# Filling the maxima stacks of heads 0 to 2 in two parts: q and k rows in the middle of a group, relative rows at its end

## The edit

`place_m` is split. `place_m_qk` issues the q rows and the k rows, `place_m_rel` the two sets of relative rows. For heads 0 to 2, `place_m_qk` is issued `MQ_AFTER` units behind the unit of the head's `place_max`, that is at units 21, 23, 28 in groups 0 and 3 of a round, 21, 25, 29 in groups 1 and 4, and 20, 23, 29 in groups 2 and 5. `place_m_rel` stays at units 28, 29 and 30. Head 3 keeps all four at the start of the next group. The number of DMAs and their sizes are as before.

```diff
+MQ_AFTER = (6, 1, 1)
...
-            def place_m(j):
+            def place_m_qk(j):
 
                 sp.dma_start(qm[0:HD, j, :].bitcast(F32), qk_a[j:GC:HPG, :]).then_inc(m_placed[j], 16)
                 sp.dma_start(km[0:HD, j, :].bitcast(F32), qk_a[GC + j:P:HPG, :]).then_inc(m_placed[j], 16)
+            def place_m_rel(j):
+
                 sp.dma_start(qm[M_W:M_W + W, j, :].bitcast(F32), rel_a[0][j:P:HPG, :]).then_inc(m_placed[j], 16)
                 sp.dma_start(qm[M_H:M_H + H, j, :].bitcast(F32), rel_a[1][j:P:HPG, :]).then_inc(m_placed[j], 16)
...
                     group, p = i * GPR + s, (s + 1) % 2
-                    place_m(HPG - 1)
+                    place_m_qk(HPG - 1)
+                    place_m_rel(HPG - 1)
...
                                 place_max(turned, p, BODY_NO[s, ("turn", turned)], i)
+                        for turned in range(HPG - 1):
+                            if u == PLACE_AT[s][turned] + MQ_AFTER[turned]:
+                                sp.wait_ge(qka_ready, group + 3)
+                                place_m_qk(turned)
                         if u == M_AT[0]:
                             sp.wait_ge(rel_a_ready, 2 * (group + 3))
                         if u in M_AT:
-                            place_m(M_AT.index(u))
+                            place_m_rel(M_AT.index(u))
```

More of the change, by code:

```diff
@@ L350, in _ @@
             for j in range(HPG):
-                place_m(j)
+                place_m_qk(j)
+                place_m_rel(j)
             for j in range(HPG):
```

## The program it belongs to

```python
attn = jnp.einsum('bqd,bkd->bqk', q, k) * scale          # 96 heads of 1024 x 1024 per layer
attn = attn.reshape(b * NH, h, w, h, w) + rel_h[..., :, None] + rel_w[..., None, :]
attn = jax.nn.softmax(attn.reshape(b * NH, h * w, h * w), axis=-1)
out = (attn @ v)  ...  @ proj_w + proj_b
x = x + layer(group_norm(x))                             # twice
```

## Baseline

| | |
|---|---|
| time, median of 3 runs (lowest, highest) | 4171.06 us (4166.14, 4177.03) |
| the profiled execution: its time, its span | 4173.79 us, 4172.1 us |
| busy, TensorE matmul / VectorE / ScalarE / GpSimd | 3737.8 / 2663.0 / 1888.4 / 832.0 us |
| share of the span, in the same order | 90% / 64% / 45% / 20% |
| DMA: bytes moved, mean rate | 492.31 MB, 118 GB/s |
| mean granted TensorE clock, share of full speed | 0.957 |

### One profiled run, no edit

The page is one execution under the profiler, slowest core; times in us unless marked ns, Lnnn a source line. Parts: engine busy times, 40 slices in busy tenths (PEclk is TensorE's granted clock), DMA queues, the critical chain, the costliest instruction groups (busy, mean ns, idle before and its releaser), DMA issues.

```text
span 4172.1 us, 79316 instructions
## 1 busy us (share of the span) xinstructions
PE 3737.8 (90%) x24532; PEld 1929.6 (46%) x24532; DVE 2663.0 (64%) x4612; ACT 1888.4 (45%) x3423; POOL 832.0 (20%) x396
## 2 busy tenths in 40 slices
PE   3899999989989998999989999899999989899898
PEld 2444445445444444445445444444444444444444
DVE  4666666666666666666666656666666666666565
ACT  0244444444444444444444444445444444444443
POOL 3221121212211221122112211221121112211121
PEclk7799999999999999999999999999999999999999
DMA  5344443455344444543444344445534444355343
GB/s 136 86 110 124 131 119 102 120 135 126 92 133 127 109 111 122 140 108 106 127 125 122 98 132 126 110 106 133 139 102 113 129 124 116 104 137 124 97 116 103
DMA packets 201852, 492.31 MB, mean 118 GB/s; under 512 B 61028, under 2 KB 102020, under 8 KB 191588
## 3 DMA queue, kind: packets, MB, share of 16 engines
q10 hardware_dynamic: 116012, 329.75, 31.0%
q1 hardware_dynamic: 85376, 156.84, 14.0%
HBM read 202.86 MB, written 193.97 MB: 95 GB/s over the span
## 4 chain that ended last, share of the span: by engine, by line
PE 60%; DVE 8%; DMA 8%; issue 6%; ACT 5%; POOL 4%; ACTq 4%; SPq 3%; POOLq 0%; DVEq 0%
PE ps_u L1023 14%; PE ps_m L987 14%; PE ps_s L1013 11%; PE ps_m L978 9%; DVE mx L758 6%; PE ps_m L941 4%; DMA qs<-d_h 4%; ACT probs L653 3%; PE ps_m L1042 2%; DMA qm<-rel_a 2%; PE ps_m L950 2%; POOL qx L472 2%; POOL rel_b L470 2%; ACTq L553 2%; DMA rsum<-rec_b 1%
## 5 line engine op out<-in xcount | busy, mean ns | idle before, releaser
L758 DVE TENSOR_REDUCE mx<-ps_m 128x1 f32<-128x512 f32 x3136 | 2005.8, 684 | 1192.7 <-PE ps_m L987 1183.9
L653 ACT ACTIVATE probs<-ps_s 128x512 f32<-128x512 f32 x3072 | 1684.4, 599 | 1423.9 <-PE ps_s L1013 1010.0
L1013 PE MATMUL ps_s<-qs,ks 128*128 128x512 f32 x3072 | 1296.5, 457 | 175.1 <-ACT probs L653 92.3
L987 PE MATMUL ps_m<-km,qm 80*128 80x512 f32 x3136 | 1235.1, 447 | 102.6 <-ACT rel_b L535 31.7
L1013 PEld LDWEIGHTS ps_s<-qs,ks 128*128 128x128 f32 x3072 | 572.3, 193 | 815.8 <-ACT probs L653 440.7
L1023 PE MATMUL ps_u<-probs,vv 128*32 128x512 f32 x6176 | 855.9, 628 | 27.1 <-DVE att L855 26.2
L987 PEld LDWEIGHTS ps_m<-km,qm 80*128 80x128 f32 x3136 | 588.2, 196 | 623.8 <-DVE mx L758 229.5
L978 PE MATMUL ps_m<-qx,tab 128*128 128x32 bf16 x9600 | 458.5, 206 | 39.2 <-POOL qx L472 34.3
L978 PEld LDWEIGHTS ps_m<-qx,tab 128*128 128x128 bf16 x9600 | 407.3, 105 | 153.6 <-issue 92.6
L470 POOL TENSOR_TENSOR rel_b<-qk,qx 64x1024 f32<-64x1024 f32 x50 | 121.4, 2428 | 1675.8 <-DVE qx L741 1675.8
L483 POOL TENSOR_TENSOR rel_a<-rel_b,zero 128x1024 fp32r<-128x1024 f32 x100 | 189.3, 1893 | 988.8 <-ACT rel_b L535 988.8
(11 more groups left out here) (86 smaller groups left out, 1259.4 us busy)
## 6 DMA issues: line engine op xcount, KB each, us to landing
qm<-rel_a SPq DMA_DIRECT2D x398, 128.0 KB, 3.4
qs<-d_w ACTq DMA_DIRECT2D x196, 256.0 KB
qs<-d_h SPq DMA_DIRECT2D x1344, 32.0 KB
ks<-d_k ACTq DMA_DIRECT2D x98, 384.0 KB
qs<-d_q ACTq DMA_DIRECT2D x98, 384.0 KB
d_q<-qk_a ACTq DMA_DIRECT2D x98, 256.0 KB, 3.4
d_k<-qk_a ACTq DMA_DIRECT2D x98, 256.0 KB, 4.3
d_w<-rel_a ACTq DMA_DIRECT2D x49, 512.0 KB, 3.1
```

Source lines behind the costliest of these rows:

```text
L653: nc.scalar.activation(probs[:, unit % RING, HALF * step:HALF * step + HALF], ps_s[n % BANKS][:], ACT.Exp).then_inc(exp_done, 1)
L758: nc.vector.tensor_reduce(mx[:, j, n // 2, n % 2:n % 2 + 1], bank[no % BANKS][:], AX.X, ALU.max).then_inc(free[no % BANKS], 1)
L987: nc.tensor.matmul(dst[:], qm[0:M_ROWS, j, P * (n // 2):P * (n // 2) + P], km[0:M_ROWS, j, HALF * (n % 2):HALF * (n % 2) + HALF], start=Tr ...
L1013: nc.tensor.matmul(ps_s[n % BANKS][:], ks[p][:, j, P * c:P * c + P], qs[p][:, j, cols], start=True, stop=True).then_inc(scores_ready, 1)
```

## A guess before measuring

TensorE, 90% busy, was taken to bound the kernel. Savings of 27 us on the next chunk's rows and 15 us on the maxima's scores, less 4 us of delays, gave 38 us: 4133 us, 8 in 10 between 4098 and 4163.

## Timing with the edit

Faster: a run takes 1.0% less time than it did.

The changed kernel takes 4134.22 us (median of 4 runs, 4123.66 to 4145.16) against 4174.05 us for the kernel before in the same comparison. The ratio is 0.9899, with a 95% interval of 0.9857 to 0.9941: 1% faster. The profiled execution took 4130.51 us, with a span of 4128.8 us, 43.3 us shorter than before.

The account below looks back on a forecast made before the run.

Parts of the forecast that it names:

- The wait for the next chunk's rows: At the group's end, TensorE's 46.0 us wait in 35 cases for relative rows falls by half to two thirds, 27 us.
- The queue reaches the next chunk's rows only about 0.6 us earlier by order alone, and the rest must come from less traffic: In SyncE's queue, VectorE's maxima copy limits order's gain to 0.6 us; less traffic shortens head 3's 5.1 us and the landings.
- 15 us less waiting of the maxima's scores: Head 0's relative fills go out two issues, 1.3 us, earlier against 1.83 us waits: 16 cases, about 15 of 29.0 us.
- The two waits, 75 us in all, as the ceiling of the gain: Around the group's end, 46.0 us for next-chunk rows and 29.0 us for late relative fills cap the gain at 75 us.
- 4 us lost to small delays: In the middle of the group, where fills move to units 20 to 25, small delays take 4 us off the gain.

## Looking back

### Why the prediction was right, and which of its steps missed

The forecast of 4133 us was met (4134 us), in part by luck. The forecast was that TensorE waits less for the relative rows of the next key chunk, because SyncE's queue reaches them earlier, and that held. But it added 15 us for another wait, of which 0.5 us came, and left the clock out, which gave some 19 us: the two errors nearly cancelled. It also had the way in which the queue gains time wrong.

**The main cause.** SyncE issues its DMAs in order. Before the change, the twelve fills of heads 0 to 2 held back the last maxima row, head 3's four fills behind it and the next chunk's relative rows behind those. A round has six groups, and the gain is made at the start of the fourth. With four fills less ahead of it, its maxima row goes out 0.3 us behind the group's first score product instead of 2.35 us, and the next chunk's rows at 5.7 us instead of 7.2 us. TensorE's wait for them in the eight fourth groups fell from 32.3 to 7.9 us, and their time at half clock from 64.9 to 13.7 us. The eight fourth groups became 42.9 us shorter, of 44 us that the whole loop gained. With the split in the third group of each round alone, which moves only the fills ahead of a fourth group, the fourth groups gained 48.2 us and the kernel took 4147.53 us (ratio 0.9917 against 0.9899 for the whole change). With 2.9 us of issue put back as six transfers of 2 KB, the fourth groups kept 2.7 us of their gain and the kernel took 4184.18 us (ratio 1.002); with the 256 KB of the moved fills put back in 1 us of issue they kept all, and it took 4136.88 us (ratio 0.9891). It is issue time in the queue, not traffic.

**The wait for the next chunk's rows: right, and its size close.** The prediction took 27 us of its 46.0 us; it fell by 30.9 us, to 15.1 us.

**The queue reaches the next chunk's rows only about 0.6 us earlier by order alone, and the rest must come from less traffic: wrong.** The 0.6 us came from one boundary, at the start of a sixth group. For sixth groups it was right (0.54 us), but they gained only 1.6 us in sum. In the fourth groups the last maxima row went out 2.04 us earlier, by order alone. The stretch from there to the next chunk's first transfer, which less traffic was to shorten, grew from 4.86 to 5.38 us, as head 3's fills took longer to issue.

**15 us less waiting of the maxima's scores, because head 0's relative fills go out 1.3 us earlier: wrong.** The wait fell by 0.5 us, from 29.0 to 28.5 us. In the groups that have it the first relative fill went out 3.4 us ahead of the group both before and after: head 0's q and k fills had left the place ahead of it, but head 2's now stand there, at unit 28. Nor would an earlier issue have been the lever. The fill lands behind the 768 KB of the next image, in all sixteen cases; with that load two units earlier the whole wait was gone and the kernel took 4083.62 us.

**The two waits, 75 us in all, as the ceiling of the gain: wrong, the clock was left out.** The idle time is not the whole cost of a wait. In the fourth groups 24.3 us of idle time and 18.7 us of TensorE's busy time went. The latter is put down to the granted clock, which fell behind the wait in all eight rounds before and in two of eight after; no run shows the clock's part by itself. Loading the next image two units earlier took 51 us more off the time, against a wait of 28.5 us; in its profile the groups concerned lost 31 us of idle and 10 us of busy time, and the rest of the 51 us is not accounted for. The Trainium skill, in "TensorE: Matmul & The Clock Gate", section "HAM oscillation — how this bites in real kernels", describes a kernel whose products run at half clock again behind each wait for a DMA; the trace agrees for the eight fourth groups before the change, with eight products at 1.93 us behind the wait in one of them and at 1.06 us without it after the change.

**4 us lost to small delays where the moved fills now go out, in the middle of a group:** not shown either way. No wait for the next chunk's rows appeared from unit 20 on. The third groups became 4.5 us longer in sum, and 13.7 us with the split in them alone, but other groups of that run, with nothing moved in them, were up to 5.6 us longer too.

**Left open.** With the split everywhere but in the third group of each round the kernel took 4160.09 us, a ratio of 0.9963 (0.9943 to 0.9984), though the fourth groups gained only 4.4 us. Some of the gain lies at other boundaries; no row names it.

### What to carry to other kernels

Read an in-order DMA queue as a resource of its own: count the issues between the last event that it waits for and the transfer that somebody needs, and move out of that string whatever was ready long before. Look at the wait in every kind of iteration, not in one: here one boundary in six made most of the gain (42.9 of 44 us in the profiles, 0.83 of 1.01% when the change was made there alone), and the one that was read first next to none. An earlier issue pays only where an engine waits for it: at two boundaries the last maxima row went out 4 us earlier, more than at the one that paid, and next to nothing of the wait lay there. Price a wait of TensorE with the slower products behind it; in this kernel the busy time saved was three quarters of the idle time saved in one case and a third in the other.

### What the runs showed of the hardware

- In this kernel a wait of less than 2 us can be followed by half clock. Before the change idle stretches of 2.9 to 3.9 us were each followed by 6.8 to 10.2 us at half clock. After it, three rounds still had stretches of 1.6 to 2.2 us: one kept the clock, the other two had 3.4 and 10.2 us at half clock. The rounds with at most 0.7 us kept it. The length of the stretch alone does not decide: with four 2 KB transfers put back, one round with 1.82 us kept the clock and one with 1.83 us had 3.4 us at half clock.
- The issue of a small transfer is not much cheaper than that of a large one: 16 rows of 128 bytes (2 KB) took about 0.42 us of SyncE's queue, 16 rows of 4 KB (64 KB) about 0.59 us.
- Issues can take more than twice as long where ScalarE's queue is issuing as well. In the fourth group of the fourth round head 3's fills, next to ScalarE's saves of q and k, took up to 1.35 us before and 1.53 us after, against about 0.5 to 0.6 us for the same lines some us earlier. The Trainium skill, in "DMA: Bandwidth & Descriptors", section "Issuing engines are not separate DMA queues", says that the transfers of all issuing engines share the same 16 DMA engines and interleave; the slower issues fit that, but no run here separates it from other causes.
